# Layer 0 of the next block moved to the front of a step in a CIN tower

### Which function is being tuned?

```python
def _cin_layer(h, x0, W, b):
    z = jnp.einsum('bhd,bmd->bhmd', h, x0).reshape(bsz, H * M, d)
    out = jnp.einsum('bcd,oc->bod', z, W) + b[None, :, None]
    return jax.nn.relu(out)
out0 = _cin_layer(inputs, inputs, W0, b0)          # 128 outputs
next_hidden = out0[:, :half, :]                    # half = 64
direct0 = out0[:, half:, :]
direct1 = _cin_layer(next_hidden, inputs, W1, b1)  # 128 outputs
z = jnp.sum(jnp.concatenate([direct0, direct1], axis=1), axis=-1)
...
h = jnp.concatenate([z, dense_ctx], axis=1)
h = jnp.maximum(h @ W_top1 + b_top1, 0.0)
h = jnp.maximum(h @ W_top2 + b_top2, 0.0)
y = h @ W_top3
```

### Which lines change?

Layer 0 of the next block becomes the first unit of a step, in front of (1, 0). The extra term is prepared one unit earlier (`TURN_AT`), the first hidden rows are sent behind the second stack copy, TensorE waits for the pooled `out1` only before (1, 0), and the poolings are divided over the units in other numbers. The number of samples pooled, of products and of matmuls is the same.

```diff
-FULL_STEP = [(1, 0), (0, 0), (1, 1), (1, 2), (1, 3)]
+FULL_STEP = [(0, 0), (1, 0), (1, 1), (1, 2), (1, 3)]
 LAST_STEP = [(1, 0), (1, 1), (1, 2), (1, 3)]
 L0_POS = FULL_STEP.index((0, 0))
-TURN_AT = 1
+TURN_AT = 0
 TOP1_AT, TOP2_AT = 2, 3
@@
             store(2, None)
-            spread_hidden(0, None)
             load_turn(2, None)
             copy_stack(1, None)
+            spread_hidden(0, None)
@@
                 order = FULL_STEP if c < NB - 1 else LAST_STEP
-                wait(pe, sums1_ready, k - 1)
-
...
                     if x[0] == 0:
                         turn_pairs(k + 1)
+                    if x == (1, 0):
+                        wait(pe, sums1_ready, k - 1)
                     whole_part(x, index, slot, sslot, acc)
@@
-            POOL1_AT = {1: (0, 8), 3: (8, 12), 4: (12, BS)}
+            POOL1_AT = {1: (0, 7), 3: (7, 10), 4: (10, BS)}
             RELU0_AT = 2
-            POOL0_AT = {2: (0, 6), 3: (6, 11), 4: (11, BS)}
+            POOL0_AT = {2: (0, 5), 3: (5, 10), 4: (10, BS)}
```

### Where does the old version spend its time?

How to read it: one execution, slowest core, us unless ns; L and a number is a source line. 1 busy time by engine, 2 the same in 40 slices (tenths; PEclk the granted TensorE clock), 3 DMA queues, 4 the chain that set the end, 5 groups by cost and what they waited for, 6 DMA issues and landing times.

```text
span 2223.4 us, 24387 instructions
## 1 busy us (share of the span) xinstructions
PE 2144.3 (96%) x6536; PEld 1208.0 (54%) x6536; DVE 2019.5 (91%) x842; ACT 1298.9 (58%) x4689; POOL 1239.5 (56%) x325
## 2 busy tenths in 40 slices
PE   2999999999999999999999999999999999999999
PEld 0555555555555555555555555555555555555554
DVE  2999999999999999999999999999999999999993
ACT  1366566566566566566566566565565565565564
POOL 4366566566566566566566566566566566563000
PEclk8999999999999999999999999999999999999999
DMA  6776776776676676776766666766666766766740
GB/s 179 181 159 155 178 159 156 177 160 152 178 158 153 178 155 156 179 155 155 180 154 156 180 153 157 180 150 159 181 148 160 182 148 160 181 148 162 172 88 7
DMA packets 165073, 351.77 MB, mean 158 GB/s; under 512 B 24737, under 2 KB 86433, under 8 KB 164866
## 3 DMA queue, kind: packets, MB, share of 16 engines
q1 hardware_dynamic: 156802, 342.61, 64.2%
q0 software_dynamic: 8192, 8.40, 1.6%
HBM read 187.34 MB, written 12.59 MB: 90 GB/s over the span
## 4 chain that ended last, share of the span: by engine, by line
PE 59%; DMA 22%; DVE 13%; ACT 3%; issue 1%; SPq 1%; POOL 0%; DVEq 0%; ACTq 0%; POOLq 0%
PE out L536 56%; DMA hid<-act 21%; DVE prods L442 13%; ACT act L701 3%; PE out L598 2%; PE out L644 1%; SPq L310 1%; DMA stack<-turn_lo 0%; POOL gathered L397 0%; DMA gathered<-table,idx_now 0%; DVEq L239 0%; ACTq L700 0%; SPq L323 0%; PE out L633 0%; PE out L647 0%
## 5 line engine op out<-in xcount | busy, mean ns | idle before, releaser
L536 PE MATMUL out<-prods,w_sb 128*128 128x512 f32 (+1 forms) x3072 | 1364.8, 590 | 68.4 <-DVE prods L442 44.3
L442 DVE TENSOR_TENSOR prods<-rot,hid 128x4096 f32<-128x4096 f32 x256 | 1131.1, 4418 | 107.1 <-DMA hid<-act 104.1
L384 POOL COPY idx_now<-rows 128x4 int32 (+1 forms) x64 | 711.5, 11116 | 706.0 <-DMA xs<-gathered 690.7
L536 PEld LDWEIGHTS out<-prods,w_sb 128*128 128x128 f32 x3072 | 575.2, 191 | 723.6 <-issue 652.8
L686 ACT CAST prod_hi<-prods 128x2048 fp32r<-128x2048 f32 (+2 forms) x320 | 513.3, 1604 | 592.1 <-PE out L536 288.3
L464 DVE TENSOR_TENSOR prod_lo<-prods,prod_hi 128x2048 fp32r<-128x2048 f32 (+2 forms) x320 | 611.6, 1912 | 31.6 <-ACT prod_hi L686 31.4
L397 POOL DMA_INDIRECT gathered<-table,idx_now x256 | 527.2, 2060 | 81.1 <-issue 68.7
L536 PE MATMUL out<-prod_hi,w_hi 128*128 128x512 f32 (+1 forms) x1088 | 456.0, 495 | 0.0
L536 PE MATMUL out<-prod_hi,w_lo 128*128 128x512 f32 (+1 forms) x1088 | 340.1, 389 | 0.0
L536 PE MATMUL out<-prod_lo,w_hi 128*128 128x512 f32 (+1 forms) x1088 | 339.5, 388 | 0.0
L723 ACT ACTIVATE out<-out,b_sb 128x64 f32<-128x64 f32 x1024 | 295.0, 291 | 13.2 <-PE out L536 8.4
(11 more groups left out here) (38 smaller groups left out, 125.5 us busy)
## 6 DMA issues: line engine op xcount, KB each, us to landing
rot<-xs SPq DMA_DIRECT2D x256, 512.0 KB, 6.5
hid<-act SPq DMA_DIRECT2D x128, 512.0 KB, 7.9
hid<-act SPq DMA_DIRECT2D x256, 256.0 KB, 7.6
base<-xs SPq DMA_DIRECT2D x64, 512.0 KB, 6.6
xs<-gathered SPq DMA_DIRECT2D x64, 128.0 KB, 6.1
stack<-turn_hi SPq DMA_DIRECT2D x128, 64.0 KB, 2.5
stack<-turn_lo SPq DMA_DIRECT2D x128, 64.0 KB, 2.5
gathered<-table,idx_now POOLq DMA_INDIRECT x256, 5.5
```

Source lines behind the costliest of these rows:

```text
L384: nc.gpsimd.tensor_copy(idx_now[g][:, :], rows[:, bass.ds(k * 4, 4)]).then_inc(idx_ready, 1)
L442: nc.vector.tensor_tensor(out_ap, tiles[:, :, :].rearrange("p (a t) n -> p a t n", a=2), factor.to_broadcast([P, NT, N]).rearrange("p (a t ...
L536: return nc.tensor.matmul(acc[:, at_col:at_col + z.shape[-1]], w, z, start=start, stop=stop)
```

### What were the times without the change?

| | |
|---|---|
| median of three runs | 2226.84 us (2224.74 to 2228.61) |
| profiled execution, its own time | 2225.2 us |
| span of its profile | 2223.4 us |
| TensorE matmuls busy | 2144.3 us (96%) |
| VectorE busy | 2019.5 us (91%) |
| ScalarE busy | 1298.9 us (58%) |
| chain that ended last: TensorE, DMA, VectorE | 59%, 22%, 13% |
| of it the DMA from `act` to `hid` | 21% |

### What happened to the run time?

New time over old: 0.974, so faster.

The changed kernel takes 2168.66 us (2167.8 to 2169.88) against 2226.84 us, a ratio of 0.974 with a 95% interval of 0.9723 to 0.9756: 58 us faster. The profiled execution spans 2166.0 us against 2223.4.

A forecast was written before the change was run, and what follows sets the result against it. TensorE was taken as nearly the limit, held back by the slightly longer loop of ReLU, transfer and product. Saving 33 us in the steps and 3 at the start gave 2226.8 - 36 = 2191 us, range 2180 to 2212.

The forecast's parts named there:

- the loop of ReLU, transfer and product: Each step's layer-0 ReLU, transfer over partitions and unit (1, 0) product: slightly longer than TensorE's work; the change ends the wait.
- kept ahead: VectorE in steady state, with 314.38 us of work in 333.70, was to stay ahead of TensorE after the change.
- 62 x 0.54 = 33 us: TensorE's idle time of 0.54 us in a 33.4 us step, claimed saved as TensorE then runs without gaps.
- The start, 3 us: Kernel start: layer 0 of block 1 partly fills the time block 0's hidden rows travel, though they leave later; estimated 3 us.
- the pooling could become the new wait: After unit (1, 3): 12 poolings instead of 9, 0.9 us more; fully exposed, about 2249 us; chance of slower 0.05.

### Why was the prediction partly right and partly wrong?

Main cause of the outcome: in the old order TensorE paused once a step for the product that waits for the transfer of the hidden rows; the new order gives the transfer one more unit of time, and the pause is gone. Steps went from 33.37 us in the mean to 32.59 us, 47.5 of the 57.4 us that the span lost. With the old order kept and only that wait taken out (the first quarter of the hidden rows not sent anew) the steps were 32.62 us, but for seven longer ones where the loop turns, and the kernel took 2188.44 us; with the new order kept and the ReLU that starts the transfer made later, so that the wait came back, they were 36.95 us in the mean.

- **That the loop of ReLU, transfer and product is just longer than TensorE's work, and that the new order ends the wait: right.** TensorE's idle time from 600 to 1600 us went from 16.3 us to none. VectorE, with some 385.6 us of work in 400, kept ahead, as forecast.
- **That the saving is the idle time, 62 x 0.54 = 33 us: too small; here the prediction failed.** It took the idle time of a busy-time profile for the price of the pause. A pause cost its idle time and about 0.26 us (0.23 to 0.29 us in each of 61 steps): 0.16 us as the tail of the last matmul, which the profile counts as busy and which overlaps the next one when there is no pause, and 0.10 us by which the first group after it takes longer, most likely for a weight load that nothing hides. Measured per step: 0.78 us, not 0.54, some 15 us over the kernel. The row to see it on was there: from 600 to 1600 us one of these matmuls lasts 588 ns in the mean, while within a group they start 430 ns apart. The Trainium skill, "TensorE: Matmul & The Clock Gate", Part 2, "Step-by-step: what each phase is for", says that the drain of one matmul overlaps the fill of the next in a stream; and "Perfetto Trace Analysis", per-instruction lifecycle (Tensor Engine Instruction), says that the end of a matmul in the profile is an estimate, "a model, not a measurement". The trace agrees with both: 588 ns against 430, and starts that tell more than durations.
- **The start, 3 us: mis-sized, it measured 8.6 us.** The sign was right, but not for the reason given. The prediction let layer 0 of block 1 fill the time in which block 0's hidden rows travel, and booked their later start as a delay that eats the gain; that later start is where the gain comes from. With the transfers put back ahead of the second stack copy the kernel took 2184.16 us, 15.5 us more, since SyncE's queue spends 12.5 us on them and layer 0 of block 1 waits behind it; its start was then some 9 us longer than that of the kernel before. TensorE also ran its start at a mean clock of 0.89 instead of 0.74.
- **That the pooling could become the new wait: it did not.** The old and the new spread of the poolings gave the same time, 2168.67 and 2168.66 us.
- **The sum:** 33 + 3 = 36 us were forecast; 47.5 + 8.6 + 1.3 = 57.4 us came. 2168.66 us lies below the range of 2180 to 2212; its lower bound left out that the idle time might be only part of the price.

### What carries over to other kernels?

Price a pause of TensorE by the starts of its matmuls around it, against the same place without a pause, and not by the idle time of the profile. Where each unit's operands come from a chain of another engine and a transfer, put a unit that doesn't need them first, and send by the same queue first what the next unit in the order needs. Ask too whether the engine that came late has lost its lead for what it makes next: 0.51 us of idle time a step cost 0.78 us, but with pauses of some 2.4 us a step grew by 4.3 us even where the clock stayed at 1.00, because further pauses followed.

### What did the runs show of the hardware?

- After pauses of up to 0.73 us of idle time in the steps of the kernel before the granted clock stayed at 1.00. In the kernel with the late ReLU, after a pause of 2.42 us with some 34 us of matmuls before it, the mean clock was 0.69 and 0.61 over the next two stretches (4.8 us in all), and it was back at 1.00 in the stretch behind. In the middle of them matmuls started 0.85 us apart instead of 0.43, so there the clock was at the lower of its two levels, 1.2 GHz. After another pause of 2.42 us it stayed at 1.00: of 60 pauses of 2.06 to 2.53 us such a fall followed 39, and their length doesn't tell them from the other 21. The Trainium skill, "TensorE: Matmul & The Clock Gate", Part 1 (The HAM clock gate), lists 1.2 and 2.4 GHz as the two states of TensorE's clock. The trace agrees: 0.85 us is twice 0.43.
- ScalarE stops for 4.2 to 5.1 us, with nothing named that it waits for, about every 196 us in the changed kernel, which is six steps, the body of its loop. Here it cost nothing; in the old order without the hidden wait it lengthened steps by up to 2 us. Its cause wasn't tried.
- GpSimd's copy of 128x4 numbers took 12.5 us in the mean before and 3.2 us after (600 to 1600 us), and 13.8 us in the kernel with the late ReLU. It is off the chain in each, and what sets it wasn't tried.
